# The head of a fused Perceiver block: zero products while rows load, keys and values between the query quarters, three context shifts behind the norm

## The chip, the cores and the metric
One program runs on one core of a Trainium2 chip. Its engines are TensorE (PE, with its weight loads PEld), VectorE (DVE), ScalarE (ACT), GpSimd (POOL) and SyncE (SP), which only issues DMAs here. The metric is the device time of one execution in microseconds, the median of several runs.

## The reference
x is 64 x 32 x 128 (batch, row, feature), the context 64 x 257 x 128. Three layers follow one another, each on a norm of x, each added to x:
```python
x = x + xattn(values=ctx, keys=ctx, query=layernorm(x))   # 16 heads of 8; q, k, v, out projections and a bias
x = x + attn(layernorm(x))                                # 8 heads of 64 over a compressed latent, rotary part
x = x + ffn(layernorm(x))                                 # 8 experts, two for each row, silu gate
```
The change touches only the start of the first layer. There, for every batch, q = layernorm(x) Wq is scaled by 8^-0.5, k and v are the context times Wk and Wv, and a softmax over 257 positions weighs v. All is computed in float32.

## The kernel before
The rows of x are held as 16 tiles of 128 rows. Every engine has one stream of instructions, written out by hand in the order in which it runs; engines wait for each other on semaphores that count up. There is no planner.

The head. SP issues the loads: x in four parts, the 128 x 128 identity, the last context position of every batch (CL), the four projection weights, mask and bias (all of them counted by in_wqk), the contexts of batches 0 to 3 into the four parts of CR, then weights of the second layer. DVE takes statistics of the 16 tiles (L595), ACT makes the inverse root (L234, L236), DVE writes the normed tiles XL (L600). PE keeps itself busy with five products of the identity (L908, keep_busy), projects CL to VL (L920), transposes XL four tiles at a time into bank n (L913, turn_x), and multiplies each such quarter, once ACT has copied it to XLT (L406, normed_out), by Wq (L917, project_queries). ACT scales the result back into XL (L409, scale_queries). A float32 product of PE shows as two records, a transpose as one.

Context shift: POOL subtracts the last position from a context in place (L301, shift_context). PE makes keys and values of batch k from the shifted context in bank 6 (L942, L943, project); ACT copies them to KV (L422, keys_and_values); the next projection waits for that copy. POOL builds masked queries QM (L290), adds the output bias to X (L338) and writes three small tiles CKB (L329) that the second layer uses.

The loop. For batch k PE computes four score products (L951), DVE their negated maxima (L620), ACT the exponentials (L430), PE turns them (L958), weighs the values (L971), and projects batch k + 3. DVE inverts the sums (L630) and POOL spreads the inverses (L297). The first four batches are written out, the rest runs in a hardware loop, the last four are again written out. DVE's first inversion stands behind a wait for the four bias additions, and PE's first loop step behind two DVE copies of absorbed second-layer weights (L659, L661) whose products (L929, L933) PE computes after batch 2's projection. SP reloads part j of CR once batch k - 4's projection is done (L251).

Behind the loop come the second attention (L1016 to L1087), routing, and the experts' products (L1168, L1176).

Of the kernel before, what the change touches and what calls it, by code (L numbers as in the profile page):

```python
# [18 lines left out]
T = B * L // 128  # L19
# [17 lines left out]
def bc(ap, shape):  # L37
    return ap.broadcast_to(shape)
def f(ap):
    return ap.bitcast(F32)  # L40
def counts(value):
    return not isinstance(value, int) or value > 0
def build(nc, x, ctxT, ctx_last, wq, wk, wv, wo, bo, w_dqT, w_kv, w_uqT, w_ukT, w_uvT, w_qr, w_out, raw_delta,
          w_router, w_experts, ident, head_mask, cos_pos, sin_pos, own_sequence, expert_rank, routing, lanes, x_table, y_table, out):
    held = ExitStack()
    with held:
        def sb(name, shape, dt=F32, stack=held):
            return stack.enter_context(nc.sbuf_tensor(name, shape, dt))
        def sem(name):
            return held.enter_context(nc.semaphore(name))  # L50
# [43 lines left out]
        OT = sb("OT", [128, 128], F32, first)  # L94
# [61 lines left out]
        bank = [PS[:, i, :] for i in range(8)]  # L156
# [3 lines left out]
        ln_step, std_ready, rstd_ready, ln_out = sem("ln_step"), sem("std_ready"), sem("rstd_ready"), sem("ln_out")  # L160
# [5 lines left out]
        rot_step, rot_act = sem("rot_step"), sem("rot_act")  # L166
        absorbed, absorbed_out = sem("absorbed"), sem("absorbed_out")
        wqr_in = sem("wqr_in")
        qm_ready, kv_proj, kv_copied = sem("qm_ready"), sem("kv_proj"), sem("kv_copied")
        scores, max_ready, exped, sums_inv = sem("scores"), sem("max_ready"), sem("exped"), sem("sums_inv")  # L170
        shifted, last_zeroed, o_shifted = sem("shifted"), sem("last_zeroed"), sem("o_shifted")
# [113 lines left out]
        def _(g):  # L285
            queries = XL[:, :, :].rearrange("p t d -> p (t d)")
            def mask_queries(k, j):
                if counts(4 * k - 12):
                    g.wait_ge(scores, 4 * k - 12)
                g.tensor_tensor(QM[:, j, :, :], bc(queries[:, bass.ds(k * L, L)].unsqueeze(1), [128, G, L]),  # L290
                                bc(HM[:, :].unsqueeze(2), [128, G, L]), ALU.mult).then_inc(qm_ready, 1)
            def spread_inverses(k, j):
                g.wait_ge(sums_inv, k + 1)
                if counts(k - 1):
                    g.wait_ge(r_turned, k - 1)
                shape = [128, G, 4, XD]
                g.tensor_tensor(RI[:, j % 2, :, :].rearrange("p g (h d) -> p g h d", d=XD), bc(BM[:, :].unsqueeze(1).unsqueeze(3), shape),  # L297
                                bc(rinv[:, :].unsqueeze(2).unsqueeze(3), shape), ALU.mult).then_inc(i_spread, 1)
            def shift_context(k, j, unit):
                g.wait_ge(in_ctx[j], 16 * unit + 16)  # L300
                g.tensor_tensor(CR[:, j, :], CR[:, j, :], bc(CL[:, bass.ds(k, 1)], [128, 2 * KC]), ALU.subtract).then_inc(shifted, 1)  # L301
            def sum_heads(k, j, unit):
                g.wait_ge(o_masked, k + 1)
                if counts(k):
                    g.wait_ge(o_summed, k)
                g.tensor_tensor(O2[:, :, :], OM[:, 0:2, :], OM[:, 2:4, :], ALU.add).then_inc(o_halved, 1)  # L306
                g.wait_ge(o_halved, k + 1)
                if j == 0 and counts(unit):
                    g.wait_ge(wo_done, unit)
                g.tensor_tensor(OT[:, L * j:L * j + L], O2[:, 0, :], O2[:, 1, :], ALU.add).then_inc(o_summed, 1)  # L310
                if j == 3:
                    g.wait_ge(o_summed, k + 1)
                    own = OT[:, :].rearrange("p (b q) -> p b q", b=4)
                    g.tensor_tensor(own, own, bc(VL[:, bass.ds(k - 3, 4)].unsqueeze(2), [128, 4, L]), ALU.add).then_inc(o_shifted, 1)
            def step(k, j, unit, last=False):
                spread_inverses(k, j)
                if not last:
                    mask_queries(k + 4, j)
                    shift_context(k + 4, j, unit + 1)
                if not isinstance(k, int) or k >= 1:  # L320
                    sum_heads(k - 1, (j - 1) % 4, unit - (j == 0))
            g.memset(KV[:, :, 0, S - 1:S], 0.0).then_inc(last_zeroed, 1)
            g.wait_ge(in_last, 16)
            for j in range(4):
                shift_context(j, j, 0)
            g.wait_ge(in_wqk, 96)
            g.wait_ge(in_rot, 48)
            for n in range(3):
                g.tensor_tensor(CKB[:, n, :, 128:132], bc(BM[:, :].unsqueeze(1), [128, 2, 4]),  # L329
                                bc(BM[:, :].unsqueeze(1), [128, 2, 4]), ALU.mult).then_inc(b["zeroed"], 1)  # L330
            g.wait_ge(q_scaled, 1)
            g.wait_ge(last_copied, 1)
            for j in range(4):
                mask_queries(j, j)
            g.wait_ge(ln_out, T)
            for n in range(4):
                s = slice(4 * n, 4 * n + 4)
                g.tensor_tensor(X[:, s, :], X[:, s, :], bc(boB[:, :].unsqueeze(1), [128, 4, D]), ALU.add).then_inc(x_biased, 1)  # L338
# [1 line left out]
            for k in range(4):  # L340
                step(k, k, 0)
# [3 lines left out]
            for k in range(B - 4, B):  # L345
                step(k, k % 4, T - 1, True)
# [47 lines left out]
        def _(a):  # L394
# [9 lines left out]
            def normed_out(n):  # L404
                a.wait_ge(ln_turned, n + 1)
                a.activation(XLT[:, 512 * n:512 * n + 512], bank[n][:, :], ACT.Copy).then_inc(ln_copied, 1)  # L406
            def scale_queries(n):
                a.wait_ge(q_ready, n + 1)
                a.activation(XL[:, 4 * n:4 * n + 4, :].rearrange("p t d -> p (t d)"), bank[n][:, :], ACT.Copy,  # L409
                             scale=XD ** -0.5).then_inc(q_scaled, 1)  # L410
            a.wait_ge(last_proj, 1)
            a.activation(VL[:, :], bank[6][:, 0:B], ACT.Copy).then_inc(last_copied, 1)
            normed_out(0)
            for n in range(1, 4):
                normed_out(n)
                scale_queries(n - 1)
            scale_queries(3)
            def keys_and_values(k, j):
                a.wait_ge(kv_proj, k + 1)
                if counts(k - 3):  # L420
                    a.wait_ge(pv_done, k - 3)
                a.activation(KV[:, j, :, 0:2 * KC], bank[6][:, :].rearrange("p (c n) -> p c n", c=2), ACT.Copy).then_inc(kv_copied, 1)  # L422
            def exps(k, j):
                if counts(k - 1):
                    a.wait_ge(p_turned, 2 * k - 2)
                    a.wait_ge(sums_inv, k - 1)
                for gr in range(G):
                    a.wait_ge(max_ready, 4 * k + gr + 1)
                    src, bias = bank[gr][:, 0:S], nmax[:, gr:gr + 1]
                    a.activation(PR[:, j % 2, gr, 0:S], src, ACT.Exp, bias=bias, accum_out=rsum[:, j % 2, gr:gr + 1]).then_inc(exped, 1)  # L430
# [5 lines left out]
            def step(k, j, last=False):  # L436
# [2 lines left out]
                turned_copy(k)  # L439
                if not last or k + 3 < B:  # L440
                    keys_and_values(k + 3, (j + 3) % 4)
            for k in range(2):
                keys_and_values(k, k)
            exps(0, 0)
            keys_and_values(2, 2)
            for k in range(4):
# [455 lines left out]
                v.tensor_tensor(X[:, s, :], X[:, s, :], Y[:, s, 1, :], ALU.add).then_inc(c["out"], 1)  # L902
        @block.tensor
        def _(t):
            t.wait_ge(in_ident, 16)
            def keep_busy(n, bk):
                for m in range(n):
                    t.matmul(bank[bk][:, 0:128], I128[:, :], I128[:, :], start=True, stop=True)  # L908
            keep_busy(5, 5)
            def turn_x(n):  # L910
                for m in range(4):
                    t.wait_ge(ln_out, 4 * n + m + 1)
                    ins = t.transpose(bank[n][:, 128 * m:128 * m + 128], XL[:, 4 * n + m, :], I128[:, :])  # L913
                ins.then_inc(ln_turned, 1)
            def project_queries(n):
                t.wait_ge(ln_copied, n + 1)
                t.matmul(bank[n][:, :], WqS[:, :], XLT[:, 512 * n:512 * n + 512], start=True, stop=True).then_inc(q_ready, 1)  # L917
# [1 line left out]
            t.wait_ge(in_wqk, 96)  # L919
            t.matmul(bank[6][:, 0:B], WvS[:, :], CL[:, :], start=True, stop=True).then_inc(last_proj, 1)  # L920
            turn_x(0)
            for n in range(1, 4):
                turn_x(n)
                project_queries(n - 1)
            project_queries(3)
            def absorb():
                t.wait_ge(in_attn, 16 * 4)
                for h in range(NH):
# [6 lines left out]
            def project(k, j, unit):  # L935
                t.wait_ge(shifted, k + 1)
                if counts(k):
                    t.wait_ge(kv_copied, k)
                else:
                    t.wait_ge(last_copied, 1)  # L940
                for ch in range(2):
                    t.matmul(bank[6][:, D * ch + 2 * KC:D * ch + 2 * KC + D], CR[:, j % 4, KC * ch:KC * ch + KC], WvS[:, :], start=True, stop=True)  # L942
                t.matmul(bank[6][:, 0:2 * KC], WkS[:, :], CR[:, j % 4, :], start=True, stop=True).then_inc(kv_proj, 1)  # L943
# [33 lines left out]
            def step(k, j, unit, last=False):  # L977
# [10 lines left out]
                turn(k, j, 1)  # L988
                if not last or k + 3 < B:
                    project(k + 3, j + 3, unit)  # L990
            for k in range(2):
                project(k, k, 0)
            t.wait_ge(q_scaled, 4)
            t.wait_ge(last_zeroed, 1)
            score(0, 0)
# [151 lines left out]
            for q in range(N2):  # L1147
                if q in (0, 4, 8, 16, 24):
                    t.wait_ge(c["steps"], (0, 4, 8, 16, 24).index(q) + 1)
                if q % T == 0:  # L1150
# [3 lines left out]
                               start=(q == 0), stop=(q == N2 - 1))  # L1154
# [98 lines left out]
```

## Time and profile before
| | us |
|---|---|
| median of 3 runs | 445.99 |
| lowest, highest | 444.79, 447.88 |
| the profiled execution | 444.27 |
| its span in the trace | 442.4 |
| PE busy | 395.7 (89%) |
| first score product starts | 22.27 |

Times in the trace count from the start of the span. The time of an execution is a little longer than its span. Matmuls are pipelined, so a record's duration is longer than its share of PE: the distance from one start to the next is the pace.

### The profile page before, as it was taken

To read this page: it belongs to the slowest core of one execution; us is meant where nothing else is said; L and a number is where in the kernel's file an instruction comes from. 1 tells how busy PE (TensorE), PEld (TensorE's weight loads), DVE (VectorE), ACT (ScalarE), POOL (GpSimd) and SP (SyncE) were. 2 spreads that over 40 slices of the span, in tenths; PEclk is the share of its full clock that TensorE was granted. 3 is DMA by queue.
4 is the path that set the end of the run, shared out by engine and by line. 5 is a ranking of instruction groups with operands and counts; after the bars stand their busy time and mean duration, and the time that the engine had idled before them with its cause. 6 is when DMAs were issued, how large, how long until landed. Compare 5 with 4: busy or idle time off the path is not lost. (4 is left out here: it accounts for less than half of the span.)

```text
span 442.4 us, 13987 instructions
## 1 busy us (share of the span) xinstructions
PE 395.7 (89%) x4106; PEld 317.0 (72%) x4106; DVE 317.5 (72%) x939; ACT 312.5 (71%) x892; POOL 231.3 (52%) x445
## 2 busy tenths in 40 slices
PE   2889999999999999999997859998887999999930
PEld 2467777777777777777765646677687999999930
DVE  5567887888888888878875675888975565555636
ACT  4478888898888898888886676743214777777524
POOL 0735656556556556566542156782004777775530
PEclk9999999999999999999999998999958999999995
DMA  6234333321333111111000000000200221111026
GB/s 179 75 85 136 102 89 90 100 85 45 96 89 92 45 36 46 37 36 47 25 3 1 0 1 0 3 1 1 96 1 25 56 55 50 54 50 45 30 74 242
DMA packets 21201, 25.67 MB, mean 58 GB/s; under 512 B 4464, under 2 KB 17712, under 8 KB 21040
## 3 DMA queue, kind: packets, MB, share of 16 engines
q1 hardware_dynamic: 18688, 21.04, 16.3%
q0 software_dynamic: 2048, 4.20, 3.2%
q8 instruction: 18, 0.29, 0.3%
q14 instruction: 15, 0.12, 0.1%
q10 hardware_dynamic: 432, 0.02, 0.1%
HBM read 21.05 MB, written 4.19 MB: 57 GB/s over the span
## 5 line engine op out<-in xcount | busy, mean ns | idle before, releaser
L430 ACT ACTIVATE PR<-PS,nmax 128x257 f32<-128x257 f32 x256 | 118.0, 474 | 25.6 <-DVE nmax L620 25.5
L620 DVE TENSOR_REDUCE nmax<-PS 128x1 f32<-128x257 f32 x256 | 91.0, 417 | 36.3 <-PE PS L951 36.3
L958 PE MATMUL PS<-I,PR 128*128 128x128 f32 x512 | 66.4, 273 | 0.0
L1168 PE MATMUL PS<-XGT,GU 128*128 (+1 forms) x468 | 59.8, 279 | 0.0
L958 PEld LDWEIGHTS PS<-I,PR 128*128 128x128 f32 x512 | 58.0, 141 | 0.3 <-issue 0.3
L1168 PEld LDWEIGHTS PS<-XGT,GU 128*128 128x128 f32 x468 | 56.6, 196 | 0.0
L306 POOL TENSOR_TENSOR O<-OM 128x64 f32<-128x64 f32 x64 | 20.4, 319 | 67.1 <-DVE OM L640 67.1
L378 POOL DMA_INDIRECT XG<-x_table,IDX x32 | 30.7, 959 | 44.6 <-DVE IDX L850 35.2
L430 ACT ACTIVATION_READ_ACCUMULATOR PR<-PS,nmax 128x1 f32 x256 | 52.0, 203 | 0.0
L951 PE MATMUL PS<-KV,QM 32*128 32x257 f32 x512 | 45.8, 427 | 1.9 <-ACT PR L430 1.2
L301 POOL TENSOR_TENSOR CR<-CR,CL 128x256 f32<-128x256 f32 x64 | 39.2, 614 | 10.1 <-DMA CR<-ctxT 10.1
L625 DVE COPY PT<-PS 128x512 f32<-128x512 f32 x64 | 43.4, 679 | 0.0
L971 PE MATMUL PS<-PT,KV 128*32 128x128 f32 x1024 | 41.3, 279 | 2.2 <-ACT PT L435 2.2
L382 POOL DMA_INDIRECT y_table<-YA,IDY x32 | 31.3, 978 | 19.0 <-DVE YA L883 13.8
L971 PEld LDWEIGHTS PS<-PT,KV 128*32 128x32 f32 x1024 | 24.1, 109 | 23.3 <-issue 23.0
L422 ACT ACTIVATE KV<-PS 128x512 f32<-128x512 f32 x64 | 39.2, 613 | 1.6 <-PE PS L943 1.6
L942 PE MATMUL PS<-WvS,CR 128*128 128x128 f32 x256 | 39.2, 276 | 0.9 <-ACT KV L422 0.8
L435 ACT ACTIVATE PT<-PS 128x512 f32<-128x512 f32 x64 | 38.9, 607 | 1.2 <-PE PS L958 1.2
L943 PE MATMUL PS<-CR,WkS 128*128 128x256 f32 x128 | 38.2, 380 | 0.0
L951 PEld LDWEIGHTS PS<-KV,QM 32*128 32x128 f32 x512 | 20.1, 182 | 23.7 <-ACT PR L430 18.6
L297 POOL TENSOR_TENSOR RI<-BM,rinv 128x128 f32<-128x128 f32 x64 | 25.5, 399 | 20.6 <-DVE rinv L630 19.8
L942 PEld LDWEIGHTS PS<-WvS,CR 128*128 128x128 f32 x256 | 33.7, 191 | 2.1 <-issue 2.1
(192 smaller groups left out, 755.4 us busy)
## 6 DMA issues: line engine op xcount, KB each, us to landing
CR<-ctxT SPq DMA_DIRECT2D x64, 128.0 KB, 2.1
WE<-w_experts SPq DMA_DIRECT2D x8, 576.0 KB, 3.8
Y<-y_table SPq DMA_DIRECT2D x4, 512.0 KB, 4.9
NAMES<-lanes SPq DMA_DIRECT2D x1, 1288.0 KB, 6.1
X<-x SPq DMA_DIRECT2D x4, 256.0 KB, 4.3
x_table<-xe SPq DMA_DIRECT2D x4, 256.0 KB, 2.8
out<-X SPq DMA_DIRECT2D x4, 256.0 KB, 2.3
XG<-x_table,IDX POOLq DMA_INDIRECT x32, 2.6
```

Of the source, the lines that this page charges most:

```text
L301: g.tensor_tensor(CR[:, j, :], CR[:, j, :], bc(CL[:, bass.ds(k, 1)], [128, 2 * KC]), ALU.subtract).then_inc(shifted, 1)
L422: a.activation(KV[:, j, :, 0:2 * KC], bank[6][:, :].rearrange("p (c n) -> p c n", c=2), ACT.Copy).then_inc(kv_copied, 1)
L430: a.activation(PR[:, j % 2, gr, 0:S], src, ACT.Exp, bias=bias, accum_out=rsum[:, j % 2, gr:gr + 1]).then_inc(exped, 1)
L435: a.activation(PT[:, 1, :], bank[5][:, :], ACT.Copy).then_inc(pt_act, 1)
L620: v.tensor_reduce(nmax[:, gr:gr + 1], bank[gr][:, 0:S], AX.X, ALU.max, negate=True).then_inc(max_ready, 1)
L625: v.tensor_copy(PT[:, 0, :], bank[4][:, :]).then_inc(pt_dve, 1)
L942: t.matmul(bank[6][:, D * ch + 2 * KC:D * ch + 2 * KC + D], CR[:, j % 4, KC * ch:KC * ch + KC], WvS[:, :], start=True, stop=True)
L943: t.matmul(bank[6][:, 0:2 * KC], WkS[:, :], CR[:, j % 4, :], start=True, stop=True).then_inc(kv_proj, 1)
L951: t.matmul(bank[gr][:, 0:S], QM[rows, j % 4, :, :].rearrange("p h q -> p (h q)"), KV[rows, j % 4, 0, :], start=True, stop=True).then_inc(s ...
L958: ins = t.transpose(bank[4 + ch][:, 128 * gr:128 * gr + 128], PR[:, j % 2, gr, KC * ch:KC * ch + KC], I128[:, :])
L971: ins = t.matmul(bank[7][32 * gr:32 * gr + 32, 384:512], KV[:, j, 1, KC * ch + 32 * gr:KC * ch + 32 * gr + 32], PT[:, ch, 128 * gr:128 * g ...
L1168: ins = t.matmul(bank[bk][:, 128 * n:128 * n + 128], GU[:, s % WRING, half + 128 * n:half + 128 * n + 128], XGT[:, bass.ds(tile_of(s, own) ...
```

## The change
It does four things. POOL clears OT first and signals it (warm_zeroed); PE waits for that and computes sixteen products of OT with itself into bank 5, which nobody reads, before it waits for the identity. Three of the four first context shifts move on POOL from ahead of the CKB tiles to behind the whole norm, the last of them between the first and the second query mask. On PE the projection of batch 0 moves between the query products 0 and 1, and that of batch 1 between 2 and 3. On ACT the copies of the keys and values follow: batch 0's behind scale_queries(0), batch 1's behind scale_queries(3). On POOL the wait for the norm moves up from the bias additions to the shifts.

```diff
+        warm_zeroed = sem("warm_zeroed")
...
+            g.memset(OT[:, :], 0.0).then_inc(warm_zeroed, 1)
             g.memset(KV[:, :, 0, S - 1:S], 0.0).then_inc(last_zeroed, 1)
             g.wait_ge(in_last, 16)
-            for j in range(4):
-                shift_context(j, j, 0)
+            shift_context(0, 0, 0)
             g.wait_ge(in_wqk, 96)
             g.wait_ge(in_rot, 48)
             for n in range(3):
                 g.tensor_tensor(CKB[:, n, :, 128:132], bc(BM[:, :].unsqueeze(1), [128, 2, 4]),
                                 bc(BM[:, :].unsqueeze(1), [128, 2, 4]), ALU.mult).then_inc(b["zeroed"], 1)
+            g.wait_ge(ln_out, T)
+            for j in range(1, 3):
+                shift_context(j, j, 0)
             g.wait_ge(q_scaled, 1)
             g.wait_ge(last_copied, 1)
-            for j in range(4):
+            mask_queries(0, 0)
+            shift_context(3, 3, 0)
+            for j in range(1, 4):
                 mask_queries(j, j)
-            g.wait_ge(ln_out, T)
...
-            normed_out(0)
-            for n in range(1, 4):
-                normed_out(n)
-                scale_queries(n - 1)
-            scale_queries(3)
...
+            normed_out(0)
+            normed_out(1)
+            scale_queries(0)
+            keys_and_values(0, 0)
+            normed_out(2)
+            scale_queries(1)
+            normed_out(3)
+            scale_queries(2)
+            scale_queries(3)
+            keys_and_values(1, 1)
...
-            for k in range(2):
-                keys_and_values(k, k)
             exps(0, 0)
             keys_and_values(2, 2)
...
+            t.wait_ge(warm_zeroed, 1)
+            for m in range(16):
+                t.matmul(bank[5][:, 0:128], OT[:, :], OT[:, :], start=True, stop=True)
             t.wait_ge(in_ident, 16)
...
             turn_x(0)
-            for n in range(1, 4):
-                turn_x(n)
-                project_queries(n - 1)
-            project_queries(3)
+            turn_x(1)
+            project_queries(0)
...
-            for k in range(2):
-                project(k, k, 0)
+            project(0, 0, 0)
+            for n in range(2, 4):
+                turn_x(n)
+                project_queries(n - 1)
+            project(1, 1, 0)
+            project_queries(3)
             t.wait_ge(q_scaled, 4)
             t.wait_ge(last_zeroed, 1)
             score(0, 0)
```

## Rows read from the trace of the kernel before

**Rows 1.** The page, busy time of each engine, share of the span, instructions.
```profile
PE 395.7 (89%) x4106; PEld 317.0 (72%) x4106; DVE 317.5 (72%) x939; ACT 312.5 (71%) x892; POOL 231.3 (52%) x445
```
**Rows 2.** The chain of waits, its first pieces: start us, us, what.
```profile
241.97 0.23 PE PS L976 x2
242.20 3.13 PE PS L908 x28
```
**Rows 3.** Windows: stretch, length, busy us of each engine, clock, DMA share, GB/s.
```profile
42.40:62.40 20.00, 20.00 (x241) 14.82 (x240) 16.59 (x53) 17.73 (x63) 12.14 (x32) 1.00 0.34 100
```
**Rows 4.** Timeline of PE, the head: start, us, what, count, idle before and its releaser.
```profile
7.93 2.51 PE L908 MATMUL PS<-I 128*128 128x128 f32 x10 [7.93 <-DMA I<-ident]
10.23 0.63 PE L920 MATMUL PS<-CL,WvS 128*128 128x64 f32 x2
10.65 1.07 PE L913 MATMUL PS<-I,XL 128*128 128x128 f32 x4
13.78 1.92 PE L917 MATMUL PS<-XLT,WqS 128*128 128x512 f32 x2
...
17.10 0.60 PE L913 MATMUL PS<-I,XL 128*128 128x128 f32 x4
17.54 2.03 PE L917 MATMUL PS<-XLT,WqS 128*128 128x512 f32 x4
...
22.27 0.72 PE L951 MATMUL PS<-KV,QM 32*128 32x257 f32 x8
23.12 0.68 PE L942 MATMUL PS<-WvS,CR 128*128 128x128 f32 x4
...
26.45 0.72 PE L951 MATMUL PS<-KV,QM 32*128 32x257 f32 x8 [0.58 <-DVE Wvo L661]
```
**Rows 5.** Timeline of DVE, the norm's tiles in narrow stretches.
```profile
10.60 0.60 DVE L600 TENSOR_SCALAR XL<-X,mean,rstd 128x128 f32<-128x128 f32 x2
...
11.11 1.21 DVE L600 TENSOR_SCALAR XL<-X,mean,rstd 128x128 f32<-128x128 f32 x2
...
12.81 2.70 DVE L600 TENSOR_SCALAR XL<-X,mean,rstd 128x128 f32<-128x128 f32 x9
```
**Rows 6.** Timeline of POOL, the head.
```profile
10.95 2.42 POOL L301 TENSOR_TENSOR CR<-CR,CL 128x256 f32<-128x256 f32 x4 [10.11 <-DMA CR<-ctxT]
13.34 0.69 POOL L329 TENSOR_TENSOR CKB<-BM 128x8 f32<-128x8 f32 x3
16.41 1.49 POOL L290 TENSOR_TENSOR QM<-XL,HM 128x128 f32<-128x128 f32 x4 [2.38 <-ACT XL L409]
17.86 4.93 POOL L338 TENSOR_TENSOR X<-X,boB 128x512 f32<-128x512 f32 x4
```
**Rows 7.** Timeline of ACT, the head.
```profile
14.03 0.60 ACT L406 ACTIVATE XLT<-PS 128x512 f32<-128x512 f32 x1 [1.67 <-PE PS L913]
15.73 0.60 ACT L409 ACTIVATE XL<-PS 128x512 f32<-128x512 f32 x1 [1.11 <-PE PS L917]
...
20.48 0.60 ACT L422 ACTIVATE KV<-PS 128x512 f32<-128x512 f32 x1 [0.28 <-PE PS L943]
```
**Rows 8.** POOL's clears, by line: duration min/median/max ns, starts, form.
```profile
L322 POOL MEMSET KV<- x1: 105/105/105, 0.7 to 0.7; 128x4 f32 x1
L384 POOL MEMSET YA<- x1: 3513/3513/3513, 298.1 to 298.1; 128x4096 f32 x1
```
**Rows 9.** Timeline of DVE, the first inversion.
```profile
26.47 0.18 DVE L630 RECIPROCAL rinv<-rsum 128x4 f32<-128x4 f32 x1
```
**Rows 10.** Timeline of SP's DMA queue.
```profile
13.12 0.47 SPq L258 DMA_DIRECT2D WdqT<-w_dqT  x1
20.48 8.95 SPq L251 DMA_DIRECT2D CR<-ctxT  x4
```
**Rows 11.** Windows, PE's timeline and the chain in the second attention.
```profile
262.00:265.00 3.00, 0.60 (x6) 0.34 (x5) 2.93 (x6) 1.36 (x3) 0.70 (x2) 1.00 0.00 0
265.00:268.60 3.60, 3.60 (x10) 2.06 (x10) 0.48 (x1) 1.75 (x5) 3.47 (x4) 0.54 0.00 0
...
264.81 0.69 PE L1039 MATMUL PS<-I,TT 128*128 128x128 f32 x4 [2.40 <-ACT XT L489]
...
265.49 3.71 PE PS L1026 x8
273.75 2.06 PE PS L1026 x8
```

## The prediction
> **What bounds the kernel now.** The page's busy shares come first: TensorE (PE) holds 89%, VectorE (DVE) 72%, ScalarE (ACT) 71% [rows 1]. The chain of waits is no help before 242 us: what it prints begins there [rows 2]. So the loop was read by a window of it: in 42.4 to 62.4 us PE is busy 20.00 of 20.00 us [rows 3]. The loop has no slack on PE. When it starts therefore sets when it ends, and the change acts on the start alone. The head is read from the timelines of its engines.
>
> The head's product is the first score, which needs all four query quarters scaled and the keys of batch 0. It starts at 22.27 us, behind the values and keys of batches 0 and 1 [rows 4]. Three things lie ahead of it.
> - The norm's 16 tiles on DVE. Alone they follow each other every 0.26 us (two end 0.60 us after the first starts, one takes 0.34). Beside GpSimd's (POOL's) context subtractions a tile takes up to 0.65 and two take 1.21, a step of 0.56 us [rows 5]. The four subtractions cover 10.95 to 13.37 [rows 6]; four tiles run slowly and cost 4 x 0.31 = 1.2 us.
> - PE's pace. Two 512-column records take 1.92 us at 13.78, four take 2.03 at 17.54: steps of 0.85 and 0.43 us. Four transposes take 1.07 us at 10.65 and 0.60 at 17.10, steps of 0.21 and 0.11 [rows 4]. That is the engine at 1.2 and then at 2.4 GHz, although the granted clock column reads 1.00 in both stretches. The records quicken at 16.2 us, after PE had worked with gaps from 7.93.
> - The order on ACT. It waits 1.67 us for the second quarter and 1.11 for the third piece, and first copies keys at 20.48, after every query [rows 7].
>
> **The change, part by part.**
> Zero products. POOL clears 128 columns of OT. The nearest clears are 0.105 us for 4 columns and 3.51 for 4,096 [rows 8]: by size 0.1 + 124 x 0.83 ns = 0.2 us, which I take; the ends are 0.1 and 3.5. PE has nothing until the identity lands at 7.93 [rows 4]. Sixteen products are 32 records, at the slow step of 0.21 us 6.8 us. From about 1.1 they end by 7.9, or earlier if the clock rises meanwhile. They cost nothing; the cover is this load. With a 3.5 us clear they would run to 10.2 or less and push the five filler products, which carry no result, and then the product at 10.23; a delay of up to 1 us is the bad end. What they can bring is the fast clock ahead of the queries, and that PE holds it through the sparse transposes.
>
> Three subtractions leave the norm. One stays beside it: one slow tile instead of four, 3 x 0.31 = 0.9 us. The norm's last tile ends at 15.51 - 0.9 = 14.6 [rows 5], the eighth at about 12.5. The three small CKB products now fall inside the norm too. Before, they ran at 13.34 to 14.03 [rows 6], while the tiles kept 0.26 us (nine of them, the first a slow one, in 2.70 us [rows 5]), so I cost them at nothing. The Trainium skill, SBUF — State Buffer, section Who interferes with whom, says that the port pair shared by VectorE and GpSimd is held for a whole instruction and the other engine blocks. The slow tiles agree with it, the CKB rows do not; by the rule up to 0.7 us would be lost again, and the sum below would be 2.0.
>
> The subtractions of contexts 1 and 2 then run at 14.7 to 15.9 (0.61 each), one query mask of 0.37 follows, then context 3 (to 16.9), three masks (to 18.0) and the four bias additions of 4.93 us together, ending at 22.9 against 22.79 before [rows 6]. Who waits: the projection of batch 1 arrives about 16.9, of batch 2 about 20.3, of batch 3 after 24; all find their contexts. DVE waits for the bias before its first inversion, which in the new order is due at 26.47 - 2.7 = 23.8 [rows 9]: 0.9 us of slack. No new wait decides.
>
> The new order on PE and ACT, at the fast steps (transposed quarter 0.43, query product 0.86, keys and values 0.88, ACT copy 0.60, 0.04 to 0.15 between them). PE ends the second quarter's transposes at 12.6 and works query 0 to 13.5, batch 0 to 14.4, quarter 2 to 14.8, query 1 to 15.7, quarter 3 to 16.1, query 2 to 16.9, batch 1 to 17.8, query 3 to 18.7 (result 18.8). ACT: quarter 1 12.9 to 13.5, scale 0 to 14.3, keys 0 from 14.55 to 15.15, quarter 2 to 15.75, scale 1 to 16.45, quarter 3 to 17.05, scale 2 to 17.7, scale 3 18.85 to 19.45, keys 1 to 20.05. Both keys copies are moved work and are counted; the second is due only after the first score, as is keys 1 before batch 2's projection. The score starts at 19.6 instead of 22.27: 2.7 us earlier.
>
> Behind it nothing new comes last: batch 2's projection (23.12, now 20.35), the absorbed weights, DVE's copies and the second score (26.45 [rows 4]) keep their distances. The sync engine's (SP's) queue is not passed by any moved step. Its context loads 4 and 5 wait for the projections and are issued at about 14.5 and 18 rather than from 20.48; the weights were all issued by 13.59 [rows 10]. Their cover is the time until step 0. So I take 2.7 for the whole, out of a head whose own bounds are 1.0 and 3.0.
>
> **Sum.** The profiled execution has 444.27 us with a span of 442.4; less 2.7 is 441.6. It lies 1.7 under the median 445.99 of the runs (444.79 to 447.88), so the median becomes 443.3 us.
>
> **Rivals.**
> 1. The clock does not hold in the head. For it: between 9.2 and 14 us PE has single transposes with gaps, and later in this trace a stretch with six records in 3.0 us (0.60 busy), ending in an idle of 2.40, is followed by a granted 0.54 [rows 11]. Against: products of 0.86 us now begin at 12.6. A low stretch of that length, placed on the full work between 12.6 and 16, halves PE's pace and takes up to 1.7 us: gain 1.0, median 445.0. The Trainium skill, TensorE: Matmul & The Clock Gate, section Why this matters for your kernels, asks only that PE not idle for long; by that rule the clock stays and the gain is the full 2.7. The later stretch makes me give this rival 0.27.
> 2. The zero products don't raise the clock (the change doesn't do what it says): for it no row of a zeroed operand stands here; against, the engine streams them like others. PE is then slow until the same 16 us and only the norm and the order help: gain 0.8, median 445.2. Chance 0.10.
> 3. Slower. In the second attention the clock falls when a gap meets the wrong moment. The eight query records at 265.49 take 3.71 us in such a stretch, 2.06 outside it at 273.75 [rows 11]: 1.65 us each time. Moving everything by 2.7 us moves each gap. This decides from 2.7 / 1.65 = 1.6 further stretches; two give +3.3 - 2.7 = +0.6, 446.6. Against it: such stretches can vanish as well. Chance 0.08.
> 4. POOL's queue becomes the wait. Its bias additions end 0.9 us ahead of need; if the norm ends late or POOL is held 1 us more by DVE's small products after the norm, every further us is lost one to one: gain about 1.5, 444.5. Chance 0.05.
> The forecast keeps 0.50.
>
> **Numbers.** 443.3 is the likeliest case. Low: the profiled execution's level with a head gain of 3.0 and half a microsecond of luck in the later clock is 440.8. High: rival 1's gain of 1.0 under a median that falls 0.6 above the one shown is 445.6, and rival 3 reaches 446.6: that is the high end. Some 0.1 lies outside at each side. About 1% (4.5 us) is what a measurement of this kernel can tell from no change. Faster by that needs a median under 441.5, 1.8 below the forecast; among runs that spread by 3.1 us I give it 0.12 of the forecast's half and 0.01 of the rest: 0.07. Slower by over 1% needs rival 3 with four stretches, or some stall not seen: 0.03. Within 1%: 0.90.
>
> **What would show it.** 32 PE records ahead of 8 us; 0.43 us steps of 512 columns at 12.6 us; DVE's last norm tile at 14.6; ACT's first keys copy near 14.55; POOL's last bias addition near 22.9; the first score at 19.6 and the second at 23.7. Steps of 0.85 between 12.6 and 16 with a score at 21.3 speak for rival 1, slow steps from the start for rival 2. A DVE inversion that follows the bias addition speaks for rival 4. The prediction is wrong if the second score moves by 2.7 and the end does not.

## The result and the profile after

The changed kernel takes 443.57 us (median of 20 runs, 441.21 to 445.39), the kernel before 445.74 in the same comparison (20 runs, 442.91 to 447.88). The ratio is 0.9950, interval 0.9931 to 0.9969: some 2.2 us faster, inside 1%. The forecast was 443.3, within 1%, and the range 440.8 to 446.6 holds the time.

One caution first. The profiled execution of the changed kernel took 445.39 us, the slowest of its 20, and that of before 444.27, with only three of its 20 below that. Laid side by side the two traces show a kernel that became 1.1 us slower. What they show of single steps is sound; their ends are not the result. PE's timeline of the changed kernel, the columns as in [rows 4] (L915 zero products, L919 identity, L924 transposes, L928 queries, L951 and L952 values and keys, L960 scores):

```profile
1.00 6.54 PE L915 MATMUL PS<-OT 128*128 128x128 f32 x32 [1.00 <-POOL OT L323]
8.31 1.38 PE L919 MATMUL PS<-I 128*128 128x128 f32 x10 [0.78 <-DMA I<-ident]
...
13.15 1.54 PE L928 MATMUL PS<-XLT,WqS 128*128 128x512 f32 x2
14.48 1.06 PE L951 MATMUL PS<-WvS,CR 128*128 128x128 f32 x4
15.34 1.06 PE L952 MATMUL PS<-CR,WkS 128*128 128x256 f32 x2
...
16.99 1.02 PE L928 MATMUL PS<-XLT,WqS 128*128 128x512 f32 x2
...
21.74 0.72 PE L960 MATMUL PS<-KV,QM 32*128 32x257 f32 x8 [0.69 <-ACT XL L414]
...
25.74 0.72 PE L960 MATMUL PS<-KV,QM 32*128 32x257 f32 x8 [0.58 <-DVE Wvo L669]
```

The zero products run where PE had nothing. The ten identity records behind them take 1.38 us instead of 2.51 [rows 4]: the engine is at 2.4 GHz before 9 us. But the four value records at 14.48 take 1.06 us and those at 19.15 in the same trace 0.61. The fast clock was lost again. Windows of the same trace, the columns as in [rows 3], the clock in the third column from the right:

```profile
10.20:13.60 3.40, 2.28 (x11) 1.45 (x12) 3.11 (x11) 1.29 (x5) 1.26 (x4) 0.99 0.84 221
13.70:17.00 3.30, 3.30 (x13) 2.50 (x12) 3.20 (x13) 1.41 (x3) 1.95 (x4) 0.51 0.40 101
```

PE had idled 1.40 us before 11.09 and then waited for the norm's tiles one by one; in the first window it was busy 2.28 of 3.40 us. Then the clock halved for the stretch in which the change had put more work. POOL and DVE are as forecast (POOL's timeline, then DVE's):

```profile
0.74 0.20 POOL L323 MEMSET OT<- 128x128 f32 x1 [0.29 <-POOLq L1258]
...
11.72 0.61 POOL L302 TENSOR_TENSOR CR<-CR,CL 128x256 f32<-128x256 f32 x1 [10.73 <-DMA CR<-ctxT]
12.29 0.69 POOL L330 TENSOR_TENSOR CKB<-BM 128x8 f32<-128x8 f32 x3
15.05 1.18 POOL L302 TENSOR_TENSOR CR<-CR,CL 128x256 f32<-128x256 f32 x2 [2.07 <-DVE XL L608]
...
18.27 4.94 POOL L343 TENSOR_TENSOR X<-X,boB 128x512 f32<-128x512 f32 x4
```
```profile
11.77 3.20 DVE L608 TENSOR_SCALAR XL<-X,mean,rstd 128x128 f32<-128x128 f32 x11
```

Eleven tiles in 3.20 us are one slow step of 0.56, nine of 0.256 and the last tile's 0.34. One shift slows one tile, and the three CKB products at 12.29 to 12.98 slow none. The whole norm takes 4.49 us, before 5.43.

**Where the head's gain went.** The second score moved from 26.45 to 25.74, and the fillers behind the loop began at 241.34 instead of about 242.04. The distance between the two is 215.60 us in this trace and 215.59 before: the loop hands on what the head gives. Then 0.7 us became a loss of 0.7 at PE's last product. From the chain of waits of the changed kernel, the queries' products of the second attention:

```profile
250.43 2.06 PE PS L1039 x8
256.96 3.26 PE PS L1039 x8
266.48 3.62 PE PS L1039 x8
274.64 2.06 PE PS L1039 x8
```

Two of them met a low clock, where before one did (3.71 us in [rows 11]). The windows 255.50 to 259.50 and 265.90 to 269.50 have a granted 0.57 and 0.53. The extra one costs 1.2 us in the products (3.26 instead of 2.06). From the first filler behind the loop to the first transposed tile of xe, from which the routing is computed, it takes 70.3 us instead of 68.7: 1.6 more.

### The profile page after: what moved, and what is told of

Same layout as the page of the kernel before. It is cut to its first block and busy times, and to the rows that moved or that the text cites. A ratio compares the mean times of both kernels' runs of the same rounds, so it can differ in the third digit from the quotient of the medians.

```text
span 443.5 us, 14053 instructions
## 1 busy us (share of the span) xinstructions
PE 401.8 (91%) x4138; PEld 323.6 (73%) x4138; DVE 317.6 (72%) x939; ACT 312.4 (70%) x892; POOL 231.3 (52%) x446
## 5 line engine op out<-in xcount | busy, mean ns | idle before, releaser
L960 PE MATMUL PS<-KV,QM 32*128 32x257 f32 x512 | 45.8, 427 | 2.6 <-ACT PR L440 1.2
L951 PE MATMUL PS<-WvS,CR 128*128 128x128 f32 x256 | 39.6, 278 | 0.0
L952 PE MATMUL PS<-CR,WkS 128*128 128x256 f32 x128 | 38.7, 385 | 0.0
L960 PEld LDWEIGHTS PS<-KV,QM 32*128 32x128 f32 x512 | 20.2, 183 | 24.9 <-ACT PR L440 18.6
L951 PEld LDWEIGHTS PS<-WvS,CR 128*128 128x128 f32 x256 | 34.3, 194 | 1.6 <-issue 1.6
```

The lines of the kernel that those rows point to most:

```text
L960: t.matmul(bank[gr][:, 0:S], QM[rows, j % 4, :, :].rearrange("p h q -> p (h q)"), KV[rows, j % 4, 0, :], start=True, stop=True).then_inc(s ...
```

## The experiments

Every kernel here ran beside the kernel before, whose medians in the three comparisons were 444.57, 444.49 and 444.50 us.

**Without the zero products.**
```diff
-            g.memset(OT[:, :], 0.0).then_inc(warm_zeroed, 1)
-            t.wait_ge(warm_zeroed, 1)
-            for m in range(16):
-                t.matmul(bank[5][:, 0:128], OT[:, :], OT[:, :], start=True, stop=True)
```


> The changed kernel without its sixteen zero products. Theory (order and norm carry the gain; the early fast clock is lost again in the sparse transposes): the median is that of the changed kernel within 0.5 us, some 443.6, ratio to before 0.995; PE steps of 0.85 us for 512 columns until somewhere between 12 and 17 us. Rival (the zero products carry it): 445.0 or more, ratio 0.998 to 1.000.

443.11 us, ratio 0.9962 (0.9936 to 0.9988): the changed kernel's, which in the next comparison had 0.9960. The trace is the best look at the new order, as here the steps are fast from 12.82 us on and stay so. PE's timeline, then ACT's (L923 queries, L946 values, L947 keys, L955 scores; L409 copies a quarter, L412 scales, L420 copies keys):

```profile
12.82 1.02 PE L923 MATMUL PS<-XLT,WqS 128*128 128x512 f32 x2
13.68 0.61 PE L946 MATMUL PS<-WvS,CR 128*128 128x128 f32 x4
...
15.00 1.02 PE L923 MATMUL PS<-XLT,WqS 128*128 128x512 f32 x2
...
18.03 1.02 PE L923 MATMUL PS<-XLT,WqS 128*128 128x512 f32 x2
19.74 0.72 PE L955 MATMUL PS<-KV,QM 32*128 32x257 f32 x8 [0.69 <-ACT XL L412]
...
23.75 0.71 PE L955 MATMUL PS<-KV,QM 32*128 32x257 f32 x8 [0.58 <-DVE Wvo L667]
```
```profile
13.88 0.60 ACT L412 ACTIVATE XL<-PS 128x512 f32<-128x512 f32 x1 [0.26 <-PE PS L923]
14.76 0.60 ACT L420 ACTIVATE KV<-PS 128x512 f32<-128x512 f32 x1 [0.28 <-PE PS L947]
...
19.09 0.60 ACT L412 ACTIVATE XL<-PS 128x512 f32<-128x512 f32 x1 [1.14 <-PE PS L923]
```

The forecast had put keys 0 at 14.55, the last scaling at 18.85 and the score at 19.6. Here they are at 14.76, 19.09 and 19.74. The schedule was right to 0.25 us, without any zero product. The new order's own last wait is ACT's 1.14 us for the last query product.

**The zero products alone**, in the kernel before.

> The kernel before with the sixteen zero products added. Theory: fast steps for the five identity products near 8 us, but little at the end: median within 0.7 us of before, ratio 0.998 to 1.001. Rival (the clock is the gain): ratio 0.996 or less, first score nearly 1 us earlier in every phase of the clock.

444.89 us, 0.9994 (0.9970 to 1.0018). PE's timeline of this kernel (L913 identity, L918 transposes, L922 queries, L956 scores):

```profile
8.19 1.38 PE L913 MATMUL PS<-I 128*128 128x128 f32 x10 [1.32 <-DMA I<-ident]
...
12.05 2.19 PE L918 MATMUL PS<-I,XL 128*128 128x128 f32 x4 [0.23 <-DVE XL L602]
14.03 1.92 PE L922 MATMUL PS<-XLT,WqS 128*128 128x512 f32 x2
15.73 1.06 PE L918 MATMUL PS<-I,XL 128*128 128x128 f32 x4
16.59 1.91 PE L922 MATMUL PS<-XLT,WqS 128*128 128x512 f32 x2
...
23.73 0.71 PE L956 MATMUL PS<-KV,QM 32*128 32x257 f32 x8
```

The clock is up at 8.2 and down from about 12 to 19. The first score of this execution, 23.73, is the latest of all of them. An early fast clock is not kept by itself; it must be in force where the work is. The expected ratio of 0.998 to 1.001 came.

**The shifts alone**: the kernel before with POOL's part of the change.

> The kernel before with only POOL's three context shifts behind the norm. Theory: the norm takes 4.5 us instead of 5.4, the first score comes up to 0.9 us earlier where PE does not bind, ratio 0.998 (0.9 of 445.7). Rival (the norm is hidden behind PE and ACT): the norm is shorter by 0.9 and the first score moves by under 0.2, ratio 1.000.

443.70 us, 0.9974 (0.9943 to 1.0005). The norm takes 4.55 us. The first score is at 20.18 with fast steps, against 21.03 in the second profile of the kernel before, also with fast steps (below): 0.85 us, as forecast. In this execution the loop gave it back:

```profile
24.36 0.72 PE L954 MATMUL PS<-KV,QM 32*128 32x257 f32 x8 [0.58 <-DVE Wvo L664]
25.00 1.64 PE L961 MATMUL PS<-I,PR 128*128 128x128 f32 x8
26.44 1.06 PE L945 MATMUL PS<-WvS,CR 128*128 128x128 f32 x4
```

Eight transposes took 1.64 us instead of 1.09: a low clock at the loop's first step. The way from second score to the fillers is 216.47 us here and 215.6 in every trace where the clock held.

**The order alone**, on PE and ACT, with POOL as before.

> The kernel before with only the keys and values of batches 0 and 1 between the query quarters, on PE and ACT. Theory: ACT's waits are filled, first score 1.2 to 1.8 us earlier at equal clock, ratio 0.997. Rival (the order only trades one wait for another as long as the norm is late): first score within 0.4 us, ratio 1.000.

445.04 us, 0.9994 (0.9966 to 1.0021). First score 22.07 (before, also with slow steps to about 16: 22.27). The trace shows the two cold query records at 14.01 (1.92 us) and then values at 15.71; the second quarter is late, as four tiles of the norm are still slow. So alone it gives 0.2 to 0.4 us at this clock (second score 26.07 instead of 26.45). With the shifts moved and the clock held it adds 20.18 - 19.74 = 0.44 at the first and 24.36 - 23.75 = 0.61 at the second score. The rival, that the order brings little while the norm is late, fits better than my theory of 1.2 to 1.8 us. The three parts alone multiply to 0.9994 x 0.9974 x 0.9994 = 0.9962, the ratio of the whole change (0.9950 and 0.9960); most of it is that of the shifts, though no part's interval excludes 1.

**The changed kernel again.**

> The changed kernel again, for a second profile and beside the next three. Theory (the head has two courses, by whether the clock falls in it): the first score is near 19.8 with no slow stretch between 12 and 17 us, or near 21.5 with one. Rival (the first profile's late score has another cause): a first score over 21 with every 512-column step at 0.43 us. Ratio to before 0.995 to 0.996.

442.81 us (441.26 to 444.79), 0.9960 (0.9935 to 0.9984). The trace again has the slow stretch, 1.06 us for four value records at 14.24, and a window of it:

```profile
13.70:17.00 3.30, 3.30 (x12) 2.33 (x12) 3.17 (x13) 1.36 (x3) 2.30 (x5) 0.58 0.22 42
```

First score 21.38, second 25.39: the slow course of the expectation, and not its rival. Both profiles of the changed kernel met the loss in the head.

**More identity products to hold the clock**, in the changed kernel; the second kernel has both edits, the third both and no zero products.
```diff
-            keep_busy(5, 5)
+            keep_busy(12, 5)
...
                 for m in range(4):
+                    if n < 2:
+                        keep_busy(1, 5)
                     t.wait_ge(ln_out, 4 * n + m + 1)
```


> The changed kernel with twelve instead of five identity products ahead of the weights, into the same unread bank: they fill PE's idle time from about 9.7 to 11.1 us. Theory: the clock then falls less often in the head, 0.3 to 0.8 us less in the median than the changed kernel, ratio to before 0.993 to 0.995. Rival (the sparse transposes behind it decide): a slow stretch still between 12 and 17 and the same median.

442.98 us, 0.9964 (0.9941 to 0.9988), no better than the changed kernel. PE's timeline (L951 values, L960 scores):

```profile
13.62 0.61 PE L951 MATMUL PS<-WvS,CR 128*128 128x128 f32 x4
...
19.68 0.72 PE L960 MATMUL PS<-KV,QM 32*128 32x257 f32 x8 [0.69 <-ACT XL L414]
```

The clock held, as the theory wanted, and it did so in all three traces of kernels with the zero products and twelve identity products (this one, the next and the one with the later fillers below). In all four traces with the zero products and only five (the changed kernel twice, the zero products alone, the changed kernel with the later fillers) the granted clock fell between 12.1 and 13.5 us. The zero products make the five short and so open an idle of 0.82 to 1.40 us behind them, which the twelve fill; behind it the single transposes follow the same norm in five of the seven (its tiles come later in the zero products alone, and the next kernel has products between them). That speaks for this idle as a condition of the fall, though seven traces are few. The second half of the theory failed: the median doesn't move. In this execution the head is 1.7 us ahead of the changed kernel's second profile (19.68 and 21.38), and the second attention gives it back: from the first filler behind the loop to the first transposed tile of xe it takes 68.7 us here and 67.0 there, and the spans are 441.2 and 441.1.

> As the kernel with twelve products, and one identity product more ahead of each of the eight transposes of the first two quarters, 8 x 0.21 us in gaps of 0.15 to 0.45. Theory: no slow stretch after the first rise in any phase, first score 19.8 to 20.0, median 0.6 to 1.2 us under the changed kernel, ratio 0.992 to 0.994. Rival (the fillers themselves delay the transposes): first score 20.3 or later, median not under the changed kernel's.

443.46 us, 0.9980 (0.9960 to 0.9999). The clock holds, and the fillers cost more than it gives. PE's timeline (L933 the last context's values, L919 fillers, L926 transposes):

```profile
10.95 0.33 PE L933 MATMUL PS<-CL,WvS 128*128 128x64 f32 x2
11.12 0.44 PE L919 MATMUL PS<-I 128*128 128x128 f32 x2
11.39 0.27 PE L926 MATMUL PS<-I,XL 128*128 128x128 f32 x1
```

The next transpose stands at 11.73: they follow each other every 0.33 us while the norm delivers every 0.26. The first score is at 20.75, 1.07 later than with the twelve alone, of which 0.26 is a later start of this execution (10.95 and 10.69 for the context's values). The rival holds.

> The kernel with the eight fillers between transposes and twelve ahead, without the sixteen zero products. Theory: the identity products alone, from 8 us on, raise the clock by 13 to 16 us, so what the zero products give is 0 to 1.5 us by the phase: median 0.3 to 0.8 over the kernel with both. Rival (zero products give nothing): equal medians within 0.3 us.

445.66 us, 1.0028 (1.0010 to 1.0046): slower than the kernel before, and 2.2 us slower than its twin with the zero products, where 0.3 to 0.8 was expected. The 24 identity records start at 7.97 at the slow pace and take 5.16 us; the context's values come at 12.97 instead of 10.95, the score at 22.77. The zero products are worth something where fillers stand behind them in the way: they make those short. The five fillers of the kernel before are done by 10.2 at either pace.

**Fillers in the second attention.** The profiles of both kernels lose time there to a low clock, behind waits of 1.7, 1.7 and 2.4 us of PE for ACT's copies. Unread identity products go into them; in the third gap the edit also makes PE wait until bank 6, into which they write, is free (b["on"]):
```diff
                     turn_keys(n + 1)
+                    if n == 1:
+                        t.wait_ge(b["on"], 1)
+                    for m in range({-1: 4, 0: 4, 1: 6}.get(n, 0)):
+                        t.matmul(bank[6][64:128, 0:128], I128[:, 64:128], I128[:, :], start=True, stop=True)
                     turn_queries(n + 1, 1)
```


> The changed kernel with unread identity products in PE's idle gaps of the second attention, ahead of the second half of the turned queries of pairs 0, 1 and 2: four, four and six products of 64 columns out, at 0.21 us each in gaps of 1.7, 1.7 and 2.4 us. Theory (part of the time lost behind the loop is a low clock that meets these gaps): no slow stretch between 244 and 275 us in any profile, the median 0.8 to 1.6 us under the changed kernel, ratio to before 0.992 to 0.994. Rival (the stretch only moves to later gaps, or the fillers delay the scores): the same median as the changed kernel, a slow stretch later.

440.67 us (439.28 to 441.24, 6 runs), ratio 0.9905 (0.9874 to 0.9936): the best kernel of the study with the next, faster than both. PE's timeline and, behind it, the chain of waits:

```profile
262.07 1.52 PE L1124 MATMUL PS<-I 128*64 128x128 f32 x12
264.54 0.66 PE L1052 MATMUL PS<-I,TT 128*128 128x128 f32 x4 [0.94 <-ACT XT L497]
265.03 2.22 PE L1039 MATMUL PS<-WQK,xlT 128*128 128x512 f32 x8
```
```profile
250.85 2.06 PE PS L1039 x8
256.93 2.13 PE PS L1039 x8
265.19 2.06 PE PS L1039 x8
```

The fillers fit into the gap (0.94 us of it is left) and every set of query records takes 2.06 to 2.13. This although the execution had a slow stretch in the head, with the first score at 21.33, and one at the loop's first step (216.44 us from the second score to the fillers).

> The same with twelve instead of five identity products in the head. Theory: both clock losses are gone, ratio 0.991 to 0.993. Rival: as the kernel with the later fillers alone.

440.77 us (6 runs), 0.9915 (0.9884 to 0.9947): the rival, the same as the changed kernel with the later fillers. First score 19.90 with a held clock; the median shows nothing of it.

> The kernel before with only the fillers in the second attention. Theory: what they save does not depend on the head, so 0.8 to 1.6 us under before, ratio 0.996 to 0.998; then the head's change and the fillers add. Rival: ratio 1.000.

441.50 us (440.35 to 442.02, 7 runs), 0.9935 (0.9906 to 0.9964). So the later fillers alone bring 2.9 us, more than the whole change, and more than I expected. The product with the change's 0.995 is 0.9885; 0.9905 was measured, and the intervals cover both. Of the 2.9 us the profiles account for 1.7 in the second attention: from the first filler behind the loop to the first transposed tile of xe it takes 67.0 us in the three kernels with these fillers and also in three of the other eleven traces, where the clock happened to hold, 68.7 with one low stretch (seven traces), 70.3 with two (one). The rest lies where the experts begin. The chain of waits of the changed kernel's second run, and of the changed kernel with the later fillers:

```profile
338.59 2.56 PE PS L1181 x12
341.36 2.56 PE PS L1181 x12
344.87 1.34 PE PS L1181 x12
```
```profile
338.74 1.35 PE PS L1185 x12
340.20 1.55 PE PS L1185 x12
342.52 1.34 PE PS L1185 x12
```

All three kernels with later fillers have fast first groups there, but so has the trace of the shifts alone; the ten others have one or two of some 2.5 us. From the first of these products to PE's last it takes 82.6 us in the four, 83.6 to 83.7 in three of the others and 85.1 to 85.2 in seven. Whether fillers 60 us earlier help there, or these executions only lay well against the clock's changes, these runs don't settle.

**The kernel before again.**

> The kernel before, unchanged, timed against itself: ratio 1.000 within 0.002, and a second profile of its head. Theory of the phases: a first score between 20.8 and 22.8 us, by when PE's records quicken. Rival: 22.3 again in every profile.

445.16 us, 0.9996 (0.9966 to 1.0027), as it should be. Its head is another one than that of [rows 4]:

```profile
13.70 1.02 PE L917 MATMUL PS<-XLT,WqS 128*128 128x512 f32 x2
...
21.03 0.72 PE L951 MATMUL PS<-KV,QM 32*128 32x257 f32 x8
...
25.21 0.72 PE L951 MATMUL PS<-KV,QM 32*128 32x257 f32 x8 [0.58 <-DVE Wvo L661]
```

The queries run fast from the start (1.02 us for two records, 1.92 in [rows 4]), and the first score comes 1.24 us earlier with not a line changed.

## Why the prediction was right, and where its steps failed

The time and the sign came out: 443.3 forecast, 443.57 measured. A gain of 2.7 was forecast; 2.2 was measured (0.9950; 0.9931 to 0.9969), and 1.8 in the second comparison (0.9960; 0.9935 to 0.9984). Step by step:

- *The norm, 0.9 us.* Right: 5.43 to 4.49, and 0.85 at the first score where the clock held. The CKB products were free, as [rows 5, 6] had said: the tiles beside them keep 0.256 us. By the exclusive lock of the Trainium skill, SBUF — State Buffer, section Who interferes with whom, they would have cost up to 0.7, by the prediction's estimate. The measurement decides for these three short ones, while the one shift left beside the norm slowed one tile (0.56), which agrees with that section.
- *The new order.* The timetable was right to 0.25 us in the trace with a held clock (19.74 for 19.6).
- *The gain of 2.7 us at the first score.* Mis-sized, and this is the term of the sum that failed. It set a timetable at the fast clock against an execution that was slow to 16 us [rows 4]. At the fast clock the kernel before has its first score at 21.03 and its second at 25.21, the new order 19.74 and 23.75: the change is 1.3 us at the first and 1.5 at the second. The other 1.2 was the clock of that one execution of before (22.27 and 21.03). Where the clock falls in the head, it is 25.74 and 25.39 against 26.45: 0.7 and 1.1, with slow stretches at different places.
- *The clock holds in the head.* Wrong in both profiles of the changed kernel: 0.51 and 0.58 granted where 1 was assumed, first score 21.74 and 21.38. Rival 1 gave 21.3 for just this and had a chance of 0.27 only. The advice of the Trainium skill, TensorE: Matmul & The Clock Gate, section Why this matters for your kernels, that PE must not idle for long, was not enough here: PE got single transposes from DVE, its longest idle just before was 1.40 us in the first trace and 0.85 in the second, and the clock fell. The chance should have followed [rows 11] more.
- *What the zero products bring.* They do what they say (rival 2 is refuted: 1.38 us for the ten records at 8.31), they cost nothing, and the clear took the 0.20 forecast. Nothing of them is seen at the end: 0.9962 without and 0.9960 with, 0.9994 alone. They did not do what the forecast wanted of them, to carry the fast clock through the transposes: with five identity products behind them it fell in four traces of four. The intervals are some 0.25% to either side, so up to 1 us either way remains possible.
- *POOL's queue.* Bias additions ended at 23.21 (22.9 forecast), in an execution whose norm began 0.4 us later than before, and DVE inverted at 25.76: no wait. The harder test is the trace without zero products, with the early score: 22.89 and 23.77, the slack of 0.9 us that was forecast. Rival 4 is refuted.
- *The loop hands it on.* Right: 215.6 us in each trace without a low clock in it.
- *Rival 3.* In the profiled execution it happened, with one further stretch for 1.6 us. The rival wanted two for a net loss, as it set them against a head gain of 2.7; against the 0.7 of this trace one was enough. In the medians it did not decide. Two side sums of the prediction are off, without effect: slower by 1% needs five such stretches and not four (4 x 1.65 - 2.7 is 3.9 us), and behind a clear of 3.5 us the zero products would have run to some 11 us at the slow pace, not to 10.2.

So why do 443.3 and 443.57 agree? In part by luck. The median of before was taken as an average of all clock courses and the profile's 2.7 subtracted whole. The change proper is 1.5 us at one clock. What lies between it and the measured 1.8 to 2.2 is within the intervals (0.9969 is 1.4 us); whether the shorter head also meets the slow clock less often, these runs don't show.

## What to carry to other kernels

A stage that another engine's work slows (here 0.56 instead of 0.26 us a tile) is relieved by moving that work behind it, and a loop without slack hands on the head's gain whole: read it once at the head and once behind the loop. Before you subtract, compare at the same clock, with the pace of one known record (here the 512-column step, 0.85 or 0.43 us) in both timetables; a second profile of the kernel before would have shown 1.2 us of the 2.7 to be chance. Fillers pay in gaps where PE waits anyway and before heavy work (2.9 us here); early ones whose clock is lost before the work comes bring nothing, and in a stream that is ready they cost.

## What the runs showed of the hardware

- The granted clock column reads 1.00 in the first 16 us of the kernel before, while two 512-column records take 1.92 us there and 1.02 in another execution. In the head the pace must be read from the records.
- The clock can fall while PE gets a transpose every 0.26 us: after the stretch with 2.28 busy of 3.40 us came 3.3 us with 0.51 granted. That stretch also held an idle of 1.40 us; in the three traces where twelve identity products filled it, the clock stayed, in two of them with nothing else between the transposes. With zeroed operands the clock rises too: ten identity records take 1.38 us behind 32 zero records and 2.51 without them.
- Executions of one kernel spread by 3 to 6 us (before 442.91 to 447.88, the shifts alone 440.74 to 446.58). The traces give 1.2 us in the head and 1.7 us for each low stretch in the second attention as parts of that; with the gaps there filled, the six or seven runs of a kernel spread by 1.7 to 2.1 us, though so few would spread less in any case.
